# Lag weights as a difference of two sets of exponentials, and a later start of the row maxima

### Which function is being tuned?

```python
# x = x + tanh(g_xattn) * autocorrelation(layernorm(x), ctx, ctx)
corr = ifft(fft(q, axis=2) * conj(fft(k, axis=2)), axis=2).real
topk = int(2 * log(L))                            # 11
w, idx = top_k(corr.transpose(0, 1, 3, 2), topk)  # per channel, over the lags
w = softmax(w, axis=-1)
for i in range(topk):
    g = minimum(idx[:, :, None, :, i] + pos, L - 1)
    out = out + w[:, :, None, :, i] * take_along_axis(v, g, axis=2)
# x = x + tanh(g_ffn) * ffn(layernorm(x))
x = x * rsqrt(mean(x * x, axis=-1) + EPS) * rmsnorm_weight
q, s = quant_act(x)                               # s = max|row| / 127, round
Wq, ws = quant_w(W)                               # the same for each row of Wg, Wu, Wd
h = silu(einsum(q, Wgq) * s * wsg) * (einsum(q, Wuq) * s * wsu)
q2, s2 = quant_act(h)
out = einsum(q2, Wdq) * s2 * wsd
```

### What was edited?

The lag weights are no longer masked and scaled before they are transposed. The exponentials `W` of all correlations are kept, and a second set is taken of `R`, the correlations in which the eleven largest are replaced by a huge negative number; the difference of the two is the exponential at the eleven lags, and zero elsewhere. TensorE forms it in the transposes: `W` times a diagonal matrix of 1/Z is accumulated with `R` times a diagonal matrix of -1/Z. GpSimd makes the diagonals; Z is summed by ScalarE over the exponentials of the eleven largest values. The weights' banks move by two places in `WORK`. Seven units instead of twelve are ready when gate and up begin, attention steps come earlier in the programs relative to the units, the tokens' transposes come after unit 7 instead of 10, and the two schedules `SCALED` and `TRANSPOSED_BY` are changed. The load of `w_rms` has a room of its own and comes earlier. Left out of the diff are two renamed semaphores, one that is new, and blank lines.

```diff
@@ -118,9 +118,9 @@
-Q_AFTER = 10
-READY = 12
-RMS_LOAD = 9
+Q_AFTER = 7
+READY = 7
+AHEAD = 9
 TRANSPOSED = []
 for _u in range(UNITS):
     if _u == Q_AFTER:
@@ -139,8 +139,8 @@
 WORK = (_two(("k", 0), ("ks", 0), ("q", 0)) + [("corr", 0, 1), ("corr", 0, 0)]
-        + _two(("k", 1), ("u", 0), ("q", 1), ("u", 1), ("wt", 0)) + [("wf", 0, i) for i in range(4)]
-        + [("corr", 1, 1), ("corr", 1, 0)] + [("agg", 0, 0), ("agg", 0, 1)] + _two(("wt", 1),)
+        + _two(("k", 1), ("u", 0), ("q", 1), ("u", 1)) + [None, None] + _two(("wt", 0),) + [("wf", 0, i) for i in range(4)]
+        + [("corr", 1, 1), ("corr", 1, 0)] + [("agg", 0, 0), ("agg", 0, 1)] + _two(("wt", 1),) + [None, None]
         + [("wf", 1, i) for i in range(4)] + [("agg", 1, 0), ("agg", 1, 1)]
         + [("s",), None]
         + [("gu", i) for i in range(NI)]
@@ -165,8 +165,8 @@
-SCALED = [17, 19, 20, 22, 23, 24, 25, 26, 26, 26, 26]
-TRANSPOSED_BY = [14, 16, 18, 20, 21, 22, 23, 23, 23, 23, 24]
+SCALED = [11, 13, 15, 17, 18, 20, 21, 23, 24, 26, 26]
+TRANSPOSED_BY = [9, 11, 13, 14, 16, 18, 19, 21, 22, 23, 24]
 HALVED, HALF_AT = NI + 4, 9
@@ -207,8 +207,9 @@
         minus_half = sb("minus_half", [P, 2])
         bn = sb("bn", [P, 2, NT, 2, 6])
         cols = sb("cols", [P, 64])
-        M1 = sb("M1", [P, HEADS, 8])
-        M2 = sb("M2", [P, HEADS, 8])
+        M = sb("M", [P, HEADS, 16])
+        M1, M2 = M[:, :, 0:8], M[:, :, 8:16]
+        top_exps = sb("top_exps", [P, HEADS, TOPK])
         nmax = sb("nmax", [P, HEADS])
         Z = sb("Z", [P, HEADS])
         rz = sb("rz", [P, HEADS])
@@ -249,12 +250,12 @@
         S1, WS = [S1_0, PT], [halves(part(D)), halves(folds[:, 0:D])]
         qn = halves(part(D))
         CR = heads(part(D))
-        R_room = part(D)
-        R = heads(R_room)
-        w_rms = R_room
+        R = heads(part(D))
         W = heads(part(D))
         WT = halves(part(D))
         ODD = heads(part(HALF))
+        w_rms = part(D)
+        DIAG = [heads(part(HALF)), ODD]
         taken[0] = 0
@@ -502,15 +504,13 @@
             load(4)
             swap_keys()
             swap_held(0)
-            for u in range(5, RMS_LOAD):
-                load(u)
             swap_held(1)
             for n, name in enumerate(("g_x", "g_f")):
                 sp.dma_start(gates[:, n:n + 1], io[name].partition_broadcast(P)).then_inc(gate_in, 16)
-
-            sp.wait_ge(mask_done, 2 * HEADS)
+            load(5)
+            load(6)
             sp.dma_start(w_rms, io["w_rms"].partition_broadcast(P)).then_inc(rms_in, 16)
-            for u in range(RMS_LOAD, UNITS):
+            for u in range(7, UNITS):
                 load(u)
                 if u == NI + 3:
@@ -559,6 +559,16 @@
                     pool.tensor_tensor(dst[:, 0, :], src[:, 0, :], src[:, 1, :], ALU.add).then_inc(fold_done[1], 1)
                     pool.tensor_tensor(dst[:, 1, :], src[:, 0, :], src[:, 1, :], ALU.subtract).then_inc(fold_done[1], 1)
+            def diagonals(h):
+
+                if h == 1:
+                    full(pool, "wt", 0, 1)
+                pool.wait_ge(inverse_sum_done, h + 1)
+                for k, sign in enumerate((1.0, -1.0)):
+                    for n in range(HEADS):
+                        pool.tensor_scalar(DIAG[k][:, n, :], ident[:, :], rz[:, n:n + 1], sign, ALU.mult,
+                                           ALU.mult).then_inc(diagonals_done, 1)
+
             def key_products(h):
                 for i in range(2):
@@ -582,10 +592,13 @@
             pool.tensor_tensor(rstd, veps, minus_half[:, :], ALU.pow).then_inc(rstd_done, 1)
             weights(1)
             fold_second()
-            weights(5)
+            weights(3)
+            diagonals(0)
             key_products(0)
             held_products(0)
-            weights(9)
+            weights(4)
+            diagonals(1)
+            weights(5)
             key_products(1)
             held_products(1)
             weights(READY)
@@ -598,7 +611,7 @@
             pool.wait_ge(mean_sq_eps_done, 1)
             pool.tensor_tensor(r2, ms2, minus_half[:, :], ALU.pow).then_inc(rms_root_done, 1)
             for p in range(NI // 2 - 1):
-                weights(min(SCALED[p - 1], SCALED[-1] - 1) if p else READY + GU_SLOTS)
+                weights(min(SCALED[p - 1], SCALED[-1] - 1) if p else AHEAD)
                 for i in (2 * p, 2 * p + 1):
                     wait_emptied(pool, "gu", i)
@@ -692,10 +705,18 @@
                 for n in range(HEADS):
                     act.activation(W[:, n, :], CR[:, n, :], ACT.Exp, bias=nmax[:, n:n + 1]).then_inc(exp_done, 1)
-            def normalise_weights(h):
-                act.wait_ge(inverse_sum_done, h + 1)
+            def sums(h):
+
                 for n in range(HEADS):
-                    act.activation(W[:, n, :], W[:, n, :], ACT.Copy, scale=rz[:, n:n + 1]).then_inc(weights_done, 1)
+                    act.wait_ge(top16_done, HEADS * h + n + 1)
+                    act.activation(top_exps[:, n, :], M[:, n, 0:TOPK], ACT.Exp, bias=nmax[:, n:n + 1],
+                                   accum_out=Z[:, n:n + 1]).then_inc(sums_done, 1)
+
+            def rest(h):
+
+                for n in range(HEADS):
+                    act.wait_ge(taken16_done, HEADS * h + n + 1)
+                    act.activation(R[:, n, :], R[:, n, :], ACT.Exp, bias=nmax[:, n:n + 1]).then_inc(rest_done, 1)
             def weight_spectra(h, step):
                 if step == 0:
@@ -715,19 +736,19 @@
             keys(1)
             held(0)
             exponents(0)
+            sums(0)
+            held(1)
+            rest(0)
+            weight_spectra(0, 0)
+            weight_spectra(0, 1)
             weights(2)
-            normalise_weights(0)
-            held(1)
-            weight_spectra(0, 0)
+            odd(1)
             weights(3)
-            weight_spectra(0, 1)
-            odd(1)
-            weights(4)
-            exponents(1)
-            weights(5)
             act.wait_ge(gate_in, 32)
             act.activation(tanhs[:, :], gates[:, :], ACT.Tanh).then_inc(gate_done, 1)
-            normalise_weights(1)
+            exponents(1)
+            sums(1)
+            rest(1)
             weight_spectra(1, 0)
             weight_spectra(1, 1)
             weights(Q_AFTER)
@@ -881,7 +902,7 @@
             def largest(h):
                 if h == 1:
-                    dve.wait_ge(mask_done, HEADS)
+                    full(dve, "wt", 0, 1)
                 for n in range(HEADS):
                     dve.max(M1[:, n, :], CR[:, n, :]).then_inc(top8_done, 1)
                 for n in range(HEADS):
@@ -897,18 +918,9 @@
                 link(dve.memset(M2[:, :, TOPK - 8:8], TAKEN), pad_done, h + 1)
                 for n in range(HEADS):
                     dve.match_replace(R[:, n, :], M2[:, n, :], R[:, n, :], TAKEN).then_inc(taken16_done, 1)
-
-            def keep(h):
-
-                for n in range(HEADS):
-                    dve.wait_ge(taken16_done, HEADS * h + n + 1)
-                    dve.wait_ge(exp_done, HEADS * h + n + 1)
-                    dve.scalar_tensor_tensor(out=W[:, n, :], in0=R[:, n, :], scalar=-1.0e38, in1=W[:, n, :],
-                                             op0=ALU.is_lt, op1=ALU.mult, accum_out=Z[:, n:n + 1]).then_inc(mask_done, 1)
-                dve.wait_ge(mask_done, HEADS * (h + 1))
-                if h == 1:
-                    dve.wait_ge(weights_done, HEADS)
-                dve.reciprocal(rz[:, :], Z[:, :]).then_inc(inverse_sum_done, 1)
+                    if n == HEADS - 2:
+                        dve.wait_ge(sums_done, HEADS * (h + 1))
+                        dve.reciprocal(rz[:, :], Z[:, :]).then_inc(inverse_sum_done, 1)
             def weighted(h):
@@ -961,16 +973,14 @@
             weights(3)
             correlations(0)
             largest(0)
-            keep(0)
             second_products()
-            weights(7)
+            weights(5)
             weighted(0)
             correlations(1)
             largest(1)
-            keep(1)
             residual(0, 0)
             residual(0, 1)
-            weights(9)
+            weights(6)
             weighted(1)
             weights(READY)
@@ -1009,7 +1019,7 @@
             dve.tensor_scalar(s_127, s, 1.0 / QMAX, None, ALU.mult).then_inc(scale_127_done, 1)
             dve.tensor_scalar(s_127_sq, s, 1.0 / QMAX, 1.0 / QMAX, ALU.mult, ALU.mult).then_inc(scale_127_sq_done, 1)
-            weights(READY + GU_SLOTS)
+            weights(AHEAD)
             def gate(p):
@@ -1215,11 +1225,21 @@
                     filled(mm, "corr", h, eo)
             def weight_transposes(h):
-                pe.wait_ge(weights_done, HEADS * (h + 1))
+
                 for half in range(2):
                     bank = use("wt", h, half)
                     for n in range(HEADS):
-                        mm = pe.transpose(bank[:, n * P:(n + 1) * P], W[:, n, half * P:(half + 1) * P], ident[:, :])
```

(25 more changed lines are left out.)

### What did one profiled run look like?

How to read it: one execution, slowest core, us unless ns; L and a number is a source line. 1 busy time by engine, 2 the same in 40 slices (tenths; PEclk the granted TensorE clock), 3 DMA queues, 4 the chain that set the end, 5 groups by cost and what they waited for, 6 DMA issues and landing times.

```text
span 201.9 us, 2881 instructions; the slowest of 8 cores (198.8 to 201.9 us)
## 1 busy us (share of the span) xinstructions
PE 167.1 (83%) x1040; PEld 117.2 (58%) x1040; DVE 154.2 (76%) x245; ACT 110.4 (55%) x142; POOL 115.6 (57%) x107
## 2 busy tenths in 40 slices
PE   0644899399999969990499979989999946999994
PEld 0211864348544523440378848778887825888983
DVE  0279999999894899488997690979994799999143
ACT  2133348662273493003697998665465698626660
POOL 0011990079980099997299398687783805068600
PEclk9997598658888886888568876888888865888899
DMA  5999978879706949049359969839996070001112
GB/s 155 245 320 331 340 274 202 202 237 278 226 1 105 288 159 370 16 157 321 149 187 300 299 256 329 310 114 314 345 394 260 0 279 0 3 0 50 57 37 72
DMA packets 8781, 40.29 MB, mean 200 GB/s; under 512 B 1346, under 2 KB 3522, under 8 KB 5056
## 3 DMA queue, kind: packets, MB, share of 16 engines
q1 hardware_dynamic: 8768, 40.11, 61.7%
HBM read 37.49 MB, written 1.05 MB: 191 GB/s over the span
## 4 chain that ended last, share of the span: by engine, by line
PE 59%; DVE 16%; issue 8%; POOL 6%; ACT 5%; DMA 4%; SPq 0%; DVEq 0%; POOLq 0%; ACTq 0%
PE work L1302 18%; PE work L1333 13%; PE work L1238 5%; PE work L1213 4%; DMA xl<-in_x 4%; PE work L1245 4%; PE work L1241 4%; POOL stage L540 4%; PE slots L1164 3%; PE work L1229 3%; DVE am L796 2%; PE slots L1170 1%; ACT wT L624 1%; DVE bn L943 1%; ACT region L737 1%
## 5 line engine op out<-in xcount | busy, mean ns | idle before, releaser
L796 DVE TENSOR_REDUCE am<-raw 128x2 f32<-128x2050 f32 (+2 forms) x28 | 67.0, 2395 | 1.1 <-DVE region L849 0.2
L540 POOL TENSOR_SCALAR stage<-raw,rw 128x1024 int8<-128x1024 f32 x43 | 48.4, 1142 | 31.4 <-DVE rw L819 31.3
L1302 PE MATMUL work<-region,wT 128*128 128x256 bf16 (+1 forms) x352 | 50.0, 312 | 0.0
L624 ACT ACTIVATE wT<-slots 128x2048 bf16<-128x2048 int8 (+1 forms) x22 | 39.7, 1845 | 18.4 <-PE slots L1164 18.3
L1302 PEld LDWEIGHTS work<-region,wT 128*128 128x128 bf16 (+1 forms) x352 | 39.1, 112 | 8.7 <-issue 0.6
L1333 PE MATMUL work<-region 128*128 128x128 bf16 x352 | 27.0, 238 | 1.7 <-ACT region L770 1.7
L1333 PEld LDWEIGHTS work<-region 128*128 128x128 bf16 x352 | 23.7, 107 | 5.2 <-ACT region L770 2.4
L1182 PE MATMUL work<-region,const 128*128 128x512 f32 x28 | 15.9, 715 | 10.5 <-DVE region L840 10.5
L1164 PE MATMUL slots<-ident,stage 128*128 128x128 f32 x86 | 17.1, 326 | 6.1 <-POOL stage L540 5.3
L606 POOL TENSOR_TENSOR region<-region 128x256 f32<-128x256 f32 x20 | 14.6, 739 | 10.5 <-ACT region L757 10.4
L667 ACT ACTIVATE region<-work 128x512 f32<-128x512 f32 x18 | 10.5, 595 | 18.6 <-PE work L1182 11.5
(11 more groups left out here) (117 smaller groups left out, 236.8 us busy)
## 6 DMA issues: line engine op xcount, KB each, us to landing
raw<-in_wgu SPq DMA_DIRECT2D x21, 1024.0 KB, 8.0
raw<-in_wd SPq DMA_DIRECT2D x6, 1376.0 KB, 7.4
region<-in_wd SPq DMA_DIRECT2D x2, 1376.0 KB, 9.2
region<-in_ctx SPq DMA_DIRECT2D x2, 512.0 KB, 7.0
xl<-in_x SPq DMA_DIRECT2D x2, 512.0 KB, 8.9
region<-region SPq DMA_DIRECT2D x4, 256.0 KB, 3.6
out<-xl SPq DMA_DIRECT2D x7, 128.0 KB, 1.8
region<-in_w_rms SPq DMA_DIRECT2D x1, 512.0 KB, 6.3
```

What stands on the lines that cost most here:

```text
L540: pool.tensor_scalar(to[:, g * D:(g + 1) * D], raw_gu(u)[:, g, :], rw[:, u, g:g + 1], QMAX, ALU.mult, ALU.mult).then_inc(rounded_by_pool, 1)
L624: act.activation(wT[:, u % WT_SLOTS].rearrange("p g (b e) n -> p (g b) e n", e=QUAD)[:, 0:blocks], slot_bytes(at, 0, blocks), ACT.Copy).th ...
L796: dve.tensor_reduce(am[:, u, 0:n], src, AX_X, ALU.max, apply_absolute_value=True).then_inc(row_max_done, 1)
L1302: mm = pe.matmul(bank[0:n, g * L:(g + 1) * L], w, qT[:, k, :], start=(k == 0), stop=(k == NK - 1))
```

### How long did it take before?

| | before |
|---|---|
| time, median of 2 runs | 204.17 us (203.17 to 205.18) |
| time of the profiled execution | 203.76 us |
| its span, slowest core | 201.9 us |
| TensorE matmul busy | 167.1 us (83%), 1040 instructions |
| VectorE busy | 154.2 us (76%), 245 instructions |
| ScalarE busy | 110.4 us (55%), 142 instructions |
| GpSimd busy | 115.6 us (57%), 107 instructions |
| HBM, mean over the span | 191 GB/s |
| the chain that ended last | TensorE 59%, VectorE 16%, issue 8%, GpSimd 6%, ScalarE 5%, DMA 4% |

### What happened to the run time?

Slower: a run takes 12.1% more time than it did.

| | before | changed |
|---|---|---|
| time, median | 204.1 us (203.17 to 205.88, 10 runs) | 229.31 us (227.73 to 230.8, 12 runs) |
| ratio to before | | 1.1207 (95%: 1.1157 to 1.1257) |
| time of the profiled execution, span | 203.76, 201.9 us | 228.31, 226.5 us |
| GpSimd busy, VectorE busy | 115.6, 154.2 us | 120.4, 151.5 us |
| first gate-up matmul | 102.09 us | 96.97 us |

The kernel became 12% slower: 24.6 us more of span. By the table, attention ends 5.1 us earlier; from there to the gate of pair 9 the changed kernel takes 66.7 us against 52.5 (+14.2), from that gate to the last pair's first 18.4 against 2.1 (+16.3), and the rest is 0.8 us shorter.

The account below looks back on a forecast made before the run. Different engines bound the kernel in turn: VectorE's top-11 search, then TensorE's matmuls in attention, TensorE in gate and up. About -3.5 us until gate and up and +3.5 us within it sum near zero: 204.5 us, range 200 to 209.5.

Parts of the forecast that it names:

- sixteen accumulated matmuls: Lag weights' transposes in attention: sixteen float32 matmuls of 0.27 us replace eight transposes, 4.3 us against 1.9.
- the first set: First set of weight transposes in attention: would begin near 35.3 us instead of 38.71, with masking and scaling passes gone.
- aggregation (1, 0): Attention step begun at 75.55 us before: would begin about 2 us earlier.
- 2 us gained, 3 lost, 4 given back: Attention: 2 us gained in first half, 3 lost on TensorE in second, about 4 returned by earlier start, fewer transposes, maxima.
- gate and up begin about 3.5 us earlier: Sum until the first gate-up matmul: about -3.5 us, including two units' transposes (1.71 us) gone from in front of it.
- With no engine slack left, waits should cost 2 us more: +3.5 us.: Gate and up, with five units moved behind attention: waits cost 2 us more, the stage +3.5 us.
- 57 of 60 us: Gate and up: VectorE gets 12 us more work, GpSimd 11.4, so both come to 57 of 60 us busy.
- 1.6 us of TensorE's transposes: Gate and up: TensorE gets 1.6 us of transposes back from the five moved units.
- The rival: Gate and up: GpSimd needs 3.0 us a unit, TensorE asks every 2.65; about 210 us; slower by over 2%: 0.26.

### Why was the prediction wrong?

**The measured outcome and its main cause.** The kernel went from 204.1 to 229.31 us because the new schedule lets VectorE and GpSimd come too late to the last units. GpSimd rounds unit 22, the first of the down weights, about 22 us later than before; its room is where unit 26 is loaded, so that load is issued at 159.95 instead of 138.06 us and lands at 173.94, and VectorE, in program order, stands before a partial maximum of unit 26 (the row maximum of its first half, placed behind the gate of pair 9; 9.6 us idle, 13.5 us at the higher clock), with two down row maxima and the last gates behind it. At a granted clock near 0.9 in place of 0.8, the kernel before takes 195.3 us and the changed one 221.14. There, letting VectorE and GpSimd run two units further, by two constants, took the time to 204.98 us; moving the partial maximum behind the last gates alone, to 212.2 and 212.7; both together, to 200.19. With the old schedule and the new lag weights the kernel took 196.3 and 198.0 us, beside 195.2 to 196.8 of before on that chip. Of the 26 us, the two edits explain 21; the cause of the last 5 is not shown.

**What held.** For each half of the channels, sixteen accumulated matmuls replace eight transposes of the lag weights. The forecast had them at 4.3 us against 1.9: they took about 4.2, and the second set of transposes had taken 1.23. It had the first set start near 35.3 instead of 38.71 us: it was 36.06. It had aggregation (1, 0) start about 2 us earlier, though its terms (2 us gained, 3 lost, 4 given back) add up to 3: it was 4.1. It had gate and up begin about 3.5 us earlier: it was 5.1. But it gave part of this to the new form. With that form and the old schedule, gate and up began at 100.1 us, against 91.5 in the changed kernel, both at the clock near 0.9. On the old schedule the masking and scaling passes taken off VectorE and ScalarE bought no measurable time: GpSimd's 8.7 us of rounding stood in front of the second norm there.

**The step that failed.** "With no engine slack left, waits should cost 2 us more: +3.5 us." This is the term for moving five units of weights from attention into gate and up. From the first gate-up to the first down matmul the stage took 67.1 us before and 97.0 after: +29.9 us, of which 14.2 before the gate of pair 9 and 16.3 between it and the last pair's gate. The forecast added up busy time, found VectorE and GpSimd at 57 of 60 us, and put the loss at 1.6 us of TensorE's transposes and 2 us of waits, the latter from no row. The engines never came near being full: VectorE and GpSimd were busy 45 and 46 of the first 67 us. What the busy time can't show is the order. The old constants let GpSimd be one or two units past what TensorE asks for in most pairs and had it round sixteen units before the first hidden products. The new ones have TensorE ask, in pairs 1, 2 and 7 among others, for the very units that GpSimd rounds behind the hidden products of the pair before (9.3, 9.5 and 8.6 us from gate to gate, where the kernel before took 5.3, 5.4 and 4.0), and they keep the partial maximum at pair 9, although the unit that its load waits for now comes three pairs later in GpSimd's order. Both could be read from the diff, the second one by following which rounding frees the room of unit 26.

**The rival.** The forecast named as the strongest way to a slower kernel a rounding that falls behind at 3.0 us a unit on GpSimd, ending at about 210 us. It pointed to the right engine and the wrong cause, and its time was 19 us short: with the same 3.0 us a unit and the same number of units in the stage, the kernel takes 200.19 us at the clock near 0.9, against 221.14, once both constants and the partial maximum are moved. GpSimd was not too slow, it was waiting, 18.5 us in front of the hidden products (10.4 before) and up to 11.4 us at once for a reciprocal of VectorE.

**In-order queues.** VectorE did not pass over the instruction that waited. With the partial maximum moved behind the last gates, the row maximum of the next unit began 4.3 us after the gate of pair 9 instead of 15.7 us (170.09 against 154.36). The Trainium skill says the same under "PSUM — Partial Sum Buffer", "Engine vs sequencer instructions": the queues of ScalarE, VectorE and GpSimd are strict FIFO. The traces agree, with these numbers.

**The load's length.** The load of unit 26 took 14.0 us from issue to landing. It was in flight together with down units ahead of it; a window of the changed kernel in that stretch:

```profile
160.00:170.00 10.00, 9.92 (x74) 8.10 (x71) 3.86 (x4) 6.67 (x12) 5.70 (x6) 0.81 1.01 308
```

The DMA engines are fully busy at 308 GB/s. The Trainium skill gives about 358 GB/s as a core's share when both cores of a pair load ("HBM Reference", "Specifications (TRN2)"); by it three down units of 1.41 MB, this one and two ahead of it, would take 11.8 us, an estimate. The trace's 308 GB/s gives 13.7 us, near the 14.0 seen, and is the one to go by here. The kernel before did move 357 GB/s from 140 to 150 us, at the same full share; why the rate differs isn't shown. The same engines lie largely idle in the second half of attention, in the changed kernel and then in the kernel before:

```profile
61.00:97.00 36.00, 26.28 (x89) 14.58 (x88) 23.02 (x34) 13.98 (x13) 18.55 (x14) 0.74 0.25 88
```

```profile
66.00:102.00 36.00, 26.50 (x73) 13.41 (x71) 30.09 (x41) 15.43 (x14) 26.07 (x19) 0.73 0.59 204
```

In the last 36 us before gate and up the loads ran at 88 GB/s instead of 204, VectorE was busy 23.0 instead of 30.1 us and GpSimd 18.6 instead of 26.1. In the kernel before, the chain that ended last runs there over TensorE's aggregations from 75.55 to 90.5 us, but from 67.9 to 75.5 over two units' row maxima (VectorE), a rounding (GpSimd) and its transposes. So a part of the units' work was hidden in attention and a part was not: with it moved out, and with the new form, gate and up began 5.1 us earlier. The change then asks for the same work and bytes in gate and up, which took 29.9 us more.

### What carries over to other kernels?

A sum of busy time bounds a stage only from below. Before work is moved into a stage where four engines hand units to one another, follow one unit through their program orders: how far each is ahead of what the next one asks for, and which operation frees the room of a later load. And when a schedule is shifted, look at every fixed place in it (here the partial maximum at pair 9) that waits for something which has just moved.

### What did the runs show of the hardware that was not expected?

TensorE's granted clock, as a mean over the kernel, was 0.79 to 0.81 on all eight cores in the first chip's profile of the kernel before, and 0.89 to 0.92 in the executions at the higher clock on the other two chips, where the same kernel took 194.7 to 196.8 us instead of 203.2 to 205.9. The faster clock moved the changed kernel less: from 228.3 us to 221.1, 3%, where the kernel before gained 4%. Its last pair waited for a load: VectorE idled 13.5 us for it at the higher clock instead of 9.6, which took back part of what TensorE gained.
